# Layer 1: B and C rows stored once per band and read back 32 times, channel-first partitions; step size as a Relu on ScalarE plus a logarithm added by GpSimd

### What does this kernel compute?

```python
x = silu(depthwise_conv_5x5(x) + conv_b)
xs = x.reshape(B, C, L)
x_dbl = jnp.einsum('kd,bdl->bkl', x_proj_w, xs)
dts, Bs, Cs = (x_dbl[:, :R], x_dbl[:, R:R + N], x_dbl[:, R + N:])      # R = 6, N = 4
delta = jax.nn.softplus(jnp.einsum('dr,brl->bdl', dt_w, dts) + dt_b[None, :, None])
A = -jnp.exp(A_logs)
log_dA = jnp.maximum(delta[:, :, None, :] * A[None, :, :, None], LOG_EPS)
P = jnp.exp(jnp.cumsum(log_dA, axis=-1))
dB_u = delta[:, :, None, :] * Bs[:, None, :, :] * xs[:, :, None, :]
hs = P * jnp.cumsum(dB_u / jnp.maximum(P, EPS), axis=-1)
y = jnp.einsum('bdnl,bnl->bdl', hs, Cs) + xs * Ds[None, :, None]
```

### What was edited?

The partitions of a tile hold channel first, then image (p = 4 c + m). The projection gives 57 rows instead of 128 (B and C of each n and image, the step-size rows, a row of ones), in full float32 with no split. ScalarE writes them once to `xd`; a DMA stores the 32 B and C rows to DRAM, and eight DMAs a band read them back, each with four rows (one per image) repeated for the 32 channels, straight into `b_rows` and `c_rows`. The spreads on TensorE, ScalarE's copies of them and GpSimd's split are gone. The step size is ScalarE's Relu of the product, written to `delta`, and GpSimd adds the logarithm to it in place; VectorE has no part in it. The step-size product is one float32 matmul instead of two of fp32r. `ps_y` and `y` have two buffers, `d_a` seven instead of six.

```diff
 HALVES = 2
 SLABS = 3
 AHEAD = 5
-ZSTEPS = 3
+ZSTEPS = 4
 U_SLOTS = 3
 U_AHEAD = U_SLOTS
 H_SLOTS = 6
 Y_LAG = 2
 Z_SLOTS = 2
-DA_SLOTS = 6
+DA_SLOTS = 7
+DA_LEAD = 5
+Y_SLOTS = 2
 N, R = 4, 6
 EPS = 1e-9
 LOG_EPS = float(np.log(np.float32(EPS)))
@@ -90,11 +92,10 @@
 STEPS = TILES * N
 
 
-XB = 32
-DT0 = 4 * GI
-ONE = DT0 + 2 * R
-XD = N * XB
-assert GI == N and ONE < XB
+DT0 = 2 * N * GI
+ONE = DT0 + GI * R
+XD = ONE + 1
+assert (BANDS * STEPS) % DA_SLOTS == 0 and (BANDS * STEPS) % H_SLOTS == 0
 assert TILES == CBS and GI * CB == 128
 
...
         ps_front = [pb(f"ps_front{i}") for i in range(2)]
         ps_prep = [pb(f"ps_prep{i}") for i in range(2)]
-        ps_bc = pb("ps_bc")
         ps_q = [pb(f"ps_q{i}") for i in range(2)]
-        ps_y = pb("ps_y")
+        ps_y = [pb(f"ps_y{i}") for i in range(Y_SLOTS)]
         no_q = ps_q[0][:, BT:BT + 1]
...
@@ -868,20 +863,23 @@
 
         PROJECT_AT = (0, 0, 1)
         XD_AT = 2
-        SPLIT_AT = 3
+        STORE_XD_AT = 3
         DELTA_AT = (3, 5, 7)
         Z_AT = (4, 6, 8)
-        SUM_AT = (7, 9, 11)
-        DXS_AT = (8, 10, 11)
-
-
-        SPREAD_B_AT, KEEP_B_AT = (6, 7, 8, 9), (7, 8, 9, 10)
-        SPREAD_C_AT, KEEP_C_AT = (10, 11), (11,)
-        SPREAD_C_NOW, KEEP_C_NOW = {0: 2, 1: 3}, {0: 1, 1: 2, 2: 3}
+        SUM_AT, SUM_NOW = (7, 10), 1
+        DXS_AT, DXS_NOW = (8,), {0: 1, 3: 2}
+
+
+        LOAD_B_AT, LOAD_C_AT, LOAD_C_NOW = (6, 7, 8, 9), (10, 11), {0: 2, 1: 3}
 
...
                 sp.wait_ge(y_kept, g * RUNS + r + 2)
-                sp.dma_start(out.rearrange("(i c) l -> i c l", c=C)[ds(g * GI, GI), t * CB:(t + 1) * CB,
+                sp.dma_start(out.rearrange("(i c) l -> c i l", c=C)[t * CB:(t + 1) * CB, ds(g * GI, GI),
                                                                     b * BT:(b + 1) * BT],
-                             y[:, :]).then_inc(y_stored, 16)
+                             y[r % Y_SLOTS][:, :]).then_inc(y_stored[r % Y_SLOTS], 16)
+
+            def store_xd(f, b):
+
+                sp.wait_ge(xd_ready, f * BANDS + b + 1)
+                sp.dma_start(bc[b].rearrange("n k m l -> (n k m) l"), xd[0:DT0, :]).then_inc(xd_stored, 16)
+
+            def row(b, which, n):
+
+                return bc[b, n, which].partition_broadcast(CB)
+
+            def load_b(f, b, n, first=False):
+
+                if first:
+                    sp.wait_ge(xd_stored, 16)
+                else:
+                    sp.wait_ge(u_done, f * S + b * STEPS - N + n + 1)
+                sp.dma_start(b_rows[n][:, :], row(b, 0, n)).then_inc(b_in[n], 16)
+
+            def load_c(f, b, n, first=False):
+
+                if not first:
+                    sp.wait_ge(hc_done, f * S + b * STEPS - N + n + 1)
+                sp.dma_start(c_rows[n][:, :], row(b, 1, n)).then_inc(c_in[n], 16)
 
             def first_slabs(f):
                 for load, k, _ in loads[:SLABS]:
                     load(f, False, k)
 
-            def group(g, ahead):
+            def group(g, ahead, first=False):
...
                         load, k, _ = todo.pop(0)
                         load(g + 1, False, k)
+                    if ahead or b + 1 < BANDS:
+                        if j == STORE_XD_AT:
+                            store_xd(f, fb)
...
-            def split(f, b, first=False):
-
-                pool.wait_ge(xd_ready, (f * BANDS + b + 1) * 2)
-                if not first:
-                    pool.wait_ge(c_ready, (f * BANDS + b) * N)
-                nc.gpsimd.tensor_tensor(parts[:, :], xd[:, :], high[:, :],
-                                        ALU.subtract).then_inc(parts_ready, 1)
+            def sum_delta(f, b, t):
+                n = f * RUNS + b * TILES + t + 1
+                pool.wait_ge(z_step, n * ZSTEPS)
+                nc.gpsimd.tensor_tensor(delta[:, t, :], delta[:, t, :], z_log[t % Z_SLOTS][:, :],
+                                        ALU.add).then_inc(delta_ready, 1)
...
 
                     if s > 0:
                         times_c(g, s - 1)
-                    if prepare and j == SPLIT_AT:
-                        split(f, fb)
-                    if prepare and j in DXS_AT[:-1]:
+                    if prepare and j in SUM_AT:
+                        sum_delta(f, fb, SUM_AT.index(j))
+                    if j == SUM_NOW:
+                        sum_delta(g, b, TILES - 1)
+                    if prepare and j in DXS_AT:
                         times_x(f, fb, DXS_AT.index(j))
+                    if j in DXS_NOW:
+                        times_x(g, b, DXS_NOW[j], b == 0 and first)
+                    if prepare and j + U_AHEAD == STEPS - N:
+
+                        pool.wait_ge(xd_stored, (f * BANDS + fb + 1) * 16)
                     if s + U_AHEAD < S:
                         times_b(g, s + U_AHEAD)
                     elif more:
                         times_b(g + 1, s + U_AHEAD - S)
-                    if prepare and j == DXS_AT[-1]:
-                        times_x(f, fb, TILES - 1)
...
-            def sum_delta(f, b, t, first=False):
-                n = f * RUNS + b * TILES + t + 1
-                dve.wait_ge(z_step, n * ZSTEPS)
-                if not first:
-                    dve.wait_ge(d_a_ready, (f * BANDS + b - 1) * STEPS + (t + 1) * N)
-                    dve.wait_ge(dxs_ready, n - TILES)
-                nc.vector.scalar_tensor_tensor(delta[:, t, :], z_bank(t)[:, 0:BT], 0.0, z_log[t % Z_SLOTS][:, :],
-                                               ALU.max, ALU.add).then_inc(delta_ready, 1)
...
                     f, fb = next_band(g, b)
                     keep_q(g, s)
                     gate(g, s)
-                    if (more or b + 1 < BANDS) and j in SUM_AT:
-                        sum_delta(f, fb, SUM_AT.index(j))
                     if s + 1 < S:
                         scan_q(g, s + 1)
...
                     src = bank[i][0:TOK, 0:CQ * BLOCKS].rearrange("p (c i b) -> p c i b", c=CQ, i=GI)
-                    dst = conv[:, :, cb * 128:(cb + 1) * 128].rearrange("p b (i c) -> p c i b",
+                    dst = conv[:, :, cb * 128:(cb + 1) * 128].rearrange("p b (c i) -> p c i b",
                                                                         i=GI)[:, k * CQ:(k + 1) * CQ, :, :]
...
             def keep_xd(f, b, first=False):
                 act.wait_ge(xd_done, f * BANDS + b + 1)
                 if not first:
-                    act.wait_ge(parts_ready, f * BANDS + b)
-                nc.scalar.activation(xd[:, :], ps_prep[0][:, 0:BT], ACT.Identity,
-                                     bias=low_rows[:, 1:2]).then_inc(xd_ready, 1)
-                nc.scalar.activation(high[:, :], ps_prep[0][:, 0:BT], ACT.Identity,
-                                     scale=low_rows[:, 0:1]).then_inc(xd_ready, 1)
+                    act.wait_ge(z_done, (f * BANDS + b) * TILES)
+                    act.wait_ge(xd_stored, (f * BANDS + b) * 16)
+                nc.scalar.activation(xd[:, :], ps_prep[0][0:XD, 0:BT], ACT.Identity,
+                                     bias=one_rows[:, 0:1]).then_inc(xd_ready, 1)
...
             def softplus(f, b, t, late, first=False):
 
                 n = (f * RUNS + b * TILES + t) * ZSTEPS
                 z = z_log[t % Z_SLOTS][:, :]
                 if late:
-                    act.wait_ge(z_step, n + 2)
+                    act.wait_ge(z_step, n + 3)
                     nc.scalar.activation(z, z, ACT.Ln, bias=1.0).then_inc(z_step, 1)
                     return
                 act.wait_ge(z_done, f * RUNS + b * TILES + t + 1)
@@ -1176,6 +1196,11 @@
                 elif not first:
                     act.wait_ge(delta_ready, f * RUNS + b * TILES)
                 nc.scalar.activation(z, z_bank(t)[:, 0:BT], ACT.Abs).then_inc(z_step, 1)
+                if not first:
+
+                    act.wait_ge(clipped, (f * BANDS + b - 1) * STEPS + (t + 1) * N)
+                    act.wait_ge(dxs_ready, f * RUNS + (b - 1) * TILES + t + 1)
+                nc.scalar.activation(delta[:, t, :], z_bank(t)[:, 0:BT], ACT.Relu).then_inc(z_step, 1)
                 act.wait_ge(z_step, n + 1)
                 nc.scalar.activation(z, z, ACT.Exp, scale=-1.0).then_inc(z_step, 1)
...
-            def keep_b(f, b, n, first=False):
-
-                act.wait_ge(b_ready, f * B_UNITS + b * N + n + 1)
-                if not first:
-                    act.wait_ge(u_done, f * S + b * STEPS - N + n + 1)
-                nc.scalar.activation(b_rows[n][:, :], ps_bc[:, 0:BT], ACT.Copy).then_inc(b_kept, 1)
-
-            def keep_c(f, b, n, first=False):
-
-                act.wait_ge(c_ready, f * B_UNITS + b * N + n + 1)
-                if not first:
-                    act.wait_ge(hc_done, f * S + b * STEPS + n + 1)
-                nc.scalar.activation(c_rows[n][:, :], ps_bc[:, 0:BT], ACT.Copy).then_inc(c_kept, 1)
-
             def keep_y(g, r):
                 act.wait_ge(y_added, g * S + (r + 1) * N + H_SLOTS)
```

(179 more changed lines are left out.)

42 lines of the change are left out of this document (10 added, 32 removed).

### What did one profiled run look like?

One profiled execution on the slowest core, in us unless ns is written; L12 is line 12 of the kernel. 1 busy time (PEld: TensorE's weight loads), 2 busy tenths in 40 slices (PEclk: granted clock), 3 DMA queues, 4 the chain that ended last, 5 costly groups with the idle time before them and its releaser, 6 DMA issues. The chain is left out here.

```text
span 4337.2 us, 74817 instructions
## 1 busy us (share of the span) xinstructions
PE 3832.3 (88%) x22806; PEld 2788.2 (64%) x22806; DVE 3180.4 (73%) x4643; ACT 2788.1 (64%) x4796; POOL 2363.8 (55%) x2504
## 2 busy tenths in 40 slices
PE   7999999999999999977888889888888888898777
PEld 6787888878787878675555545545545555455432
DVE  3767667676758585705977978878878778788898
ACT  1545445453637272747877877878778778778875
POOL 0323223232314141405877868777868778777798
PEclk9999999999999999988997978979979979889977
DMA  7565555546464744274423324424324334243100
GB/s 233 146 181 155 168 165 155 174 136 193 120 213 99 237 101 165 74 186 90 107 73 92 103 55 108 109 56 104 102 59 109 81 78 112 62 102 97 39 20 22
DMA packets 314885, 507.50 MB, mean 117 GB/s; under 512 B 190000, under 2 KB 255248, under 8 KB 314144
## 3 DMA queue, kind: packets, MB, share of 16 engines
q1 hardware_dynamic: 314432, 502.08, 42.3%
HBM read 424.94 MB, written 77.07 MB: 116 GB/s over the span
## 5 line engine op out<-in xcount | busy, mean ns | idle before, releaser
L522 ACT ACTIVATE act_h<-ps_up,b 128x448 f32<-128x448 f32 x672 | 408.4, 633 | 789.1 <-PE ps_up L640 788.9
L1013 POOL TENSOR_TENSOR h<-h,c_rows 128x448 f32<-128x448 f32 x672 | 762.9, 1135 | 103.8 <-ACT c_rows L1210 53.3
L319 POOL TENSOR_TENSOR h_low<-act_h,h_high 128x448 fp32r<-128x448 f32 x224 | 287.2, 1282 | 902.0 <-ACT h_high L527 901.9
L1000 POOL TENSOR_TENSOR u<-dxs,b_rows 128x448 f32<-128x448 f32 x672 | 763.9, 1137 | 27.0 <-ACT b_rows L1203 20.4
L1380 PE MATMUL ps_y<-h,ident 128*128 128x448 f32 x1344 | 725.5, 627 | 42.5 <-POOL h L1013 32.1
L1082 DVE TENSOR_TENSOR_SCAN ps_q<-d_a,q_last,ps_q 128x448 f32<-128x448 f32 x576 | 659.6, 1145 | 25.2 <-ACT d_a L1195 25.2
L1109 DVE TENSOR_TENSOR_SCAN h<-d_a,h_last,ps_q 128x448 f32<-128x448 f32 x576 | 645.7, 1121 | 9.7 <-PE ps_y L1380 9.6
L1307 PEld LDWEIGHTS ps_front<-win,taps 120*112 120x112 f32 x4608 | 537.8, 188 | 137.5 <-issue 136.5
L613 PE MATMUL ps_stage<-win,taps 124*112 124x112 f32 x6144 | 607.9, 260 | 2.7 <-DVE w_low L366 2.7
L613 PEld LDWEIGHTS ps_stage<-win,taps 124*112 124x112 f32 x6144 | 607.7, 178 | 3.3 <-DVE w_low L366 2.8
L1307 PE MATMUL ps_front<-win,taps 120*112 120x112 f32 x4608 | 550.1, 273 | 5.4 <-ACT win L1145 3.7
(11 more groups left out here) (93 smaller groups left out, 7118.2 us busy)
## 6 DMA issues: line engine op xcount, KB each, us to landing
taps<-in_t_dram SPq DMA_DIRECT2D x192, 896.0 KB, 5.2
taps<-in_t_dram SPq DMA_DIRECT2D x192, 672.0 KB, 4.8
xres<-in_x_dram SPq DMA_DIRECT2D x224, 168.0 KB, 2.5
x_dram<-x1o SPq DMA_DIRECT2D x224, 168.0 KB, 2.0
x1pad<-x_dram SPq DMA_DIRECT2D x96, 392.0 KB, 8.0
out_dram<-y SPq DMA_DIRECT2D x168, 224.0 KB
xpad<-in_x_dram SPq DMA_DIRECT2D x29, 1176.0 KB, 10.6
conv<-in_x_dram SPq DMA_DIRECT2D x3, 1176.0 KB, 15.3
```

The lines of the kernel that those rows point to most:

```text
L319: nc.gpsimd.tensor_tensor(h_low[u % 2][:, 1, :], act_h[u % 2][:, 1, :], h_high[u % 2][:, 1, :], ALU.subtract).then_inc(h_low_ready[1], 1)
L522: nc.scalar.activation(act_h[u % 2][:, t, :], ps_up[t][:, 0:BT], ACT.Gelu, bias=b1[:, t:t + 1]).then_inc(gelu_done, 1)
L1000: nc.gpsimd.tensor_tensor(u[s % U_SLOTS][:, :], dxs[:, t, :], b_rows[n][:, :], ALU.mult).then_inc(u_done, 1)
L1013: nc.gpsimd.tensor_tensor(h[s % H_SLOTS][:, :], h[s % H_SLOTS][:, :], c_rows[n][:, :], ALU.mult).then_inc(hc_done, 1)
```

### How long did it take before?

| what | value |
|---|---|
| median of 3 runs | 4344.35 us (4328.0 to 4345.21) |
| the profiled execution | 4339.02 us, span 4337.2 us, granted TensorE clock 0.916 |
| busy in the span | PE 88%, DVE 73%, ACT 64%, POOL 55% |
| 2200 to 2420 us (layer 1) | PE 188.71, DVE 172.46, ACT 167.65, POOL 160.92 of 220 us; clock 0.85, DMA share 0.33, 82 GB/s |
| 3520 to 3740 us (layer 1) | PE 196.53, DVE 183.70, ACT 175.03, POOL 173.50 of 220 us; clock 0.93, DMA share 0.42, 105 GB/s |
| 3960 to 4180 us (last group) | PE 174.61, DVE 194.41, ACT 171.64, POOL 183.25 of 220 us; clock 0.90, DMA share 0.16 |
| spreads (TensorE to `ps_bc`), 2200 to 3960 us | 328, 167.8 us |
| copies of C and of B rows (ScalarE), the same stretch | 164 each, 91.4 and 90.2 us |
| VectorE's copy of `q_last` | 418, 131 ns each |
| TensorE's product for the step size, high and low part | 123 each, 508 and 389 ns |
| TensorE's `ps_y` product of `skip` | 246, 659 ns each; waited 135.9 us for ScalarE's `y` |
| load of the convolution's weights | 192 of 672 KB in layer 1, 4.8 us from issue to landing |

### What was predicted before the run?

No engine was full before; after the change GpSimd (36.4 us a band) and VectorE (36.3) would be nearly full. With gaps and waits 39.5 us instead of 42.9, over 56 bands about 190 us: 4160 us, range 4070 to 4280.

### Did it help?

Run time went down by 5.1%.

4117.94 us median (4105.94 to 4131.57) against 4344.78 us: ratio 0.9485, 95% interval 0.9456 to 0.9515. The change saves 227 us. The profiled execution took 4118.71 us (span 4116.9 us, granted clock 0.925).

What follows compares the result with a forecast made beforehand.

Steps and rivals of the forecast that it cites:

- Moving the three sums of the step size from VectorE to GpSimd: On VectorE, its sums (1.9 us a band) and its 148 us wait for the logarithm go; GpSimd gains three sums.
- GpSimd at about 36.4 us of work a band becomes nearly full: GpSimd's work a band rises from 34.1 to about 36.4 us, beside VectorE's 36.3; both are then nearly full.
- The 3.1 us of gaps: Allowance above GpSimd's 36.4 us to reach 39.5 us a band: small gaps, some waits for ScalarE's logarithm and silu bursts.
- GpSimd's waits for the split's input and the C rows (7.7 us a band) go: GpSimd's 163 us waiting for the split's input and 152 us for C rows, 7.7 us a band, are taken away.
- TensorE's spreads and its wait for the output bank would go: On TensorE, the spreads (4.1 us a band) and 136 us of waiting for the one output bank go.
- A band at 39.5 us, 190 us in all: A band falls from 42.9 to 39.5 us, 3.4 us saved, about 190 us over 56 bands.
- The other side: late rows behind the weights in one queue, 4 to 5 us a band: Row loads landing late behind convolution weights make GpSimd wait 4 to 5 us every band: about 4390 us; slower given 0.09.

### Why the prediction held in time and not in its parts

**The main cause of the gain is the rows through DRAM, which take the B and C rows out of the in-order lists of TensorE, ScalarE and GpSimd.** With the step size left as it was and all else changed, the kernel took 4076.4 us, 268 us less than before; the whole change took 4117.9. With one output bank the changed kernel took 4199.6 us, and 4600.2 when matmuls and copies brought the rows in place of the DMAs. The forecast of 4160 was 42 us off, in part by luck: its 190 us stood for the rows and the moved sums together, where the rows alone gave 268 us and the sums took 42 back, and the two errors work against each other.

- *Moving the three sums of the step size from VectorE to GpSimd was counted as gain: VectorE's sums (1.9 us a band) and its wait for the logarithm (3.6 us) would go.* This step failed (a band is 12 steps; waits and busy times here and below are those of layer 1, from 2200 to 3960 us in the kernel before and from 2200 to 3740 us in the others). The wait went, and came back as waiting for GpSimd: with the step-size part alone the kernel took 4469.2 us, 125 more than before, and VectorE's wait for GpSimd's product rose from 2.8 to 7.3 us a band. Put back on VectorE in the changed kernel, the sums save 42 us. The forecast left out who waits for a sum: ScalarE makes the decays from it, and stood 87.6 us in 40 bands waiting for GpSimd's sum after the change, against 23.6 us in 41 bands for VectorE's with the sums put back. A sum takes 0.62 us on VectorE, which reads the product straight from its bank, and 1.13 on GpSimd. The Trainium skill, GPSIMD Engine Reference, section Engine selection, puts elementwise two-input work on VectorE and calls GpSimd about two times slower at it; the traces agree with 1.8 times.
- *GpSimd at about 36.4 us of work a band becomes nearly full.* Right: the durations of its instructions add up to 36.1 us a band, and since neighbours overlap it was busy 34.8, 91% of the stretch. The 3.1 us of gaps that the forecast put on top came from no row; its idle time is 3.7 us a band. One 0.93 us operation a band put back on it, with the wait that the split had, costs 62 us. The three sums, 3.4 us a band on the same engine, cost only 42 us net of what they spare VectorE; a price for them was missing from the forecast.
- *GpSimd's waits for the split's input and the C rows (7.7 us a band) go.* Right in kind; 2.7 us a band of waiting for C rows from DRAM came in their place. How the 268 us fall to the pieces is only partly measured. Put back one by one into the changed kernel: one output bank instead of two 82 us; the split and its wait 62 us; the spreads' work on TensorE (put into the kernel with one bank) 9, the copies' work on ScalarE 10, six decay buffers instead of seven 8, these three within the noise. That leaves some 100 to 120 us that no run puts down to one piece: the order in which spread, copy and next spread waited for each other over one bank is the likely cause, but the new layout and the projection without a split were not timed alone. A kernel that brought the rows in that way again, with no split, took 4600 us and had GpSimd waiting 11.3 us a band for rows and VectorE 10.5 for the decay; it shows that the chain costs much, but it is heavier than the old one (TensorE 93% busy, 87% in the kernel before), so its share of the gain stays open. The single costs need not add up either.
- *TensorE's spreads and its wait for the output bank would go.* Both were listed and not priced. The spreads' 4.1 us a band cost close to nothing when 5.0 us of products were put back as work, though TensorE was the fullest engine on the page before; the granted clock was 0.93 in that stretch and 0.90 without them, which hides part of the price. The bank, 3.3 us a band of TensorE's waits, was worth 82 us: ScalarE's copies of the convolution wait for what stands behind it in TensorE's list, 267.3 us in the stretch with one bank and 165.9 with two.
- *A band at 39.5 us, 190 us in all.* It came to 38.5 us and 227 us. The gap between the two is what is left of two errors: the rows were taken too low, and the sums had the wrong sign.
- *The other side: late rows behind the weights in one queue, 4 to 5 us a band.* It happened in part: GpSimd waits 2.7 us a band for C rows, nearly all after bursts of silu, in pieces of up to 10 us. In the longest of them SyncE issued the row 0.7 us after the load of an image slab of the convolution, which had waited for TensorE. With those loads put ahead of the slabs the kernel took 4112.6 us, no difference: the wait for C rows halved (52.8 us) and as much came up (50.4 us) for the stored rows, which the late projection holds up. A row load of 224 KB lands in about 3 us, a store of the rows in 1.6 us (medians); in the stretch the fastest load of a C row took 2.6 us and the slowest 8.4.

### What carries over to other kernels?

Before work is moved to another engine, price it at that engine's busy share after the change: on GpSimd at 91% one added operation a band counted about in full here, and the wait that the move took from VectorE came back as waits of VectorE and ScalarE for GpSimd. Ask too which engine waits for the result. A broadcast made by matmul and copy cost little here as work (9 and 10 us) and held up the engines as a chain through two in-order lists and one bank; a few loads from DRAM issued early enough (here three steps ahead in the lists, some 10 us, for a landing of 3 us) take it off both lists and free a bank. Bundle such a change only after each part has been timed alone: here one part cost 42 us of what the other won.

### What did the runs show of the hardware?

Added work on TensorE came with a higher clock and hardly more time: with 5.0 us of products a band put back, the granted clock of the profiled execution was 0.945 against 0.927 (0.93 against 0.90 in the stretch; 0.942 to 0.946 against 0.921 to 0.927 over four runs each), the 448-column additions into the output bank took 576 ns against 616, and the time rose by 9 us. The row loads put the DMA share from 0.35 to 0.54 with the operations of VectorE and GpSimd as long as before: VectorE's scans 1145 and 1146 ns, GpSimd's products 1137 and 1136 ns.
